# A Mamba-2 layer with a feed-forward layer: first norm by quarters of tokens, clamps on VectorE, transposes behind a first slice

### What is the reference?

```
x = x + norm(mamba(norm(x)))          # hidden x: 2 x 512 x 512
x = x + norm(ffn(norm(x)))            # silu(h1) * h3 with low-rank additions, 1376 hidden

mamba: proj = h @ in_proj_w.T  -> gate (8192), xBC (8192 + 2*8*128), dt (128 heads)
  xBC = silu(causal convolution over 4 tokens of xBC + bias)
  dt = clip(softplus(dt + dt_bias), 0.001, 100);  dA = -dt * (1 .. 128)
  per chunk of 128 tokens: cs = cumsum(dA)
    scores[l, s] = (C[l] . B[s]) * exp(cs[l] - cs[s]) for s <= l
    y = scores @ (x * dt) + (C @ state) * exp(cs) + D * x
    state = state * exp(cs[last]) + B.T @ (exp(cs[last] - cs) * dt * x)
  out = (group rms norm of y * silu(gate)) @ out_proj_w.T
```

### What does the change do?

The first sequence's norm is done in two halves of its tokens, with its transposes laid out by quarter of tokens (one bank each), and the products of a quarter's step sizes wait for that quarter alone. GpSimd puts the low part of the step-size weights between the two halves' scales. The 16 clamps of the first chunk go from ScalarE to VectorE behind the last taps; that chunk's exponentials go behind the last Silu of step 0. In step 1, the transposes of chunks 1 to 3 and the work of VectorE that hangs on them (`with_dt`, `scores`) come behind the first slice of the chunk; ScalarE does the second sequence's softplus next to the exponentials at the end of chunk 0, and the cumulative sums come before the last states of chunk 1.

```diff
+        def behind(t, c):
+            return t == 1 and c > 0
-        def ahead(c):
-            return c in (1, 2)
+        def ahead(t, c):
+            return c in (1, 2) and not behind(t, c)
...
             pool.wait_ge(s_half, 1)
-            norm_scale(("in", 0))
+            first_scale(0, s_lne0, s_lnr0)     # norm_scale of two of the four quarters
+            advance(("dt", 0, 0))
+            first_scale(1, s_lne, s_lnr)
             advance(RING[SW - 1])
...
@@ ScalarE
+            def part_high(j):
+                act.wait_ge(s_tr, j + 1)
+                act.copy(xT_h[:, 0, :, tok(j)], by_kt(bank[T_BANKS[j]])).then_inc(s_trh, 1)
...
+            first_part(1)
+            advance(("dt", 0, 0))
+            part_high(0)
+            part_high(1)
+            first_part(3)
             advance(RING[0])
-            act.wait_ge(s_less, 1)
-            for j in (2, 3):
-                act.activation(scratch(0, j), acc[:, 0, j, :], ACT.Identity, bias=less[:, j:j + 1], scale=lnr[:, 1, j:j + 1]).then_inc(s_xna, 1)
-            for kt in range(KT):
-                token_high(("in", 0), kt, bank[T_BANKS[kt]])
+            part_high(2)
+            part_high(3)
             advance(RING[SW - 1])
...
             tap_first(4)
-            clamped(0, 0, 0)
             tap_first(5)
-            clamped(0, 0, 1)
+            conv_silu(0, 3)
             tap_first(6)
-            clamped(0, 0, 2)
-            clamped(0, 0, 3)
-            decays(0, 0)
-            conv_silu(0, 3)
             conv_silu(0, 4)
             tap_first(7)
             conv_silu(0, 5)
             conv_silu(0, 6)
             conv_silu(0, 7)
+            decays(0, 0)
...
@@ ScalarE, step
                 for k in waiting:
                     conv_silu(u, k)
+                if (t, c) == (1, 0):
+                    softplus_exp(1)
                 if len(ring) <= 4 and follows is not None:
                     decays(*follows)
+                if (t, c) == (1, 0):
+                    softplus_log(1)
...
@@ VectorE
+            def first_clamps(half):
+                if half == 0:
+                    dve.wait_ge(s_cs[0], 16)
+                    dve.wait_ge(s_gs[0], 16)
+                for h in range(half * HH, (half + 1) * HH):
+                    last = dve.tensor_scalar(pm[:, 0, h, :], pm[:, 0, h, :], gs[:, 0, R_CS, h:h + 1], 0.0, ALU.subtract, ALU.min)
+                    if h % 4 == 3:
+                        last.then_inc(s_rel, 1)
...
-            stats(("in", 0), input_part)
-            first_norm()
-            for kt in range(KT):
-                token_low(("in", 0), kt, bank[T_BANKS[kt]])
+            first_stats(0)
+            first_norm(0, s_lnr0, s_xn0)
+            first_stats(1)
+            part_low(0)
+            first_norm(1, s_lnr, s_xn)
+            for j in range(1, NC):
+                part_low(j)
...
             for k in range(2, CT):
                 taps(0, k)
+            for half in range(2):
+                first_clamps(half)
...
@@ VectorE, step (the same place in TensorE's step holds turn_x)
+                        if seen == 1 and behind(t, c):
+                            with_dt(v, c)
+                            scores(v, c)
                         if seen == 2 and v is not None:
                             y_half(v, c, 0)
...
@@ TensorE
+            def turn_part(j, done, count):
+                pe.wait_ge(done, count)
+                for kt in range(KT):
+                    mm = pe.transpose(bank[T_BANKS[j]][:, tok(kt)], scratch(0, j)[:, kt * P:(kt + 1) * P], IDENT)
+                mm.then_inc(s_tr, 1)
...
                 for j in range(NC):
+                    if b == 0:
+                        if j == 2:
+                            turn_part(2, s_xn, 1)
+                            turn_part(3, s_xna, 2)
+                        pe.wait_ge(s_trl, j + 1)
                     for kt in range(KT):
...
-            for n, (j, done, count) in enumerate(((0, s_xn0, 1), (2, s_xna, 1), (1, s_xn, 1), (3, s_xna, 2))):
-                pe.wait_ge(done, count)
-                for kt in range(KT):
-                    mm = pe.transpose(bank[T_BANKS[kt]][:, tok(j)], scratch(0, j)[:, kt * P:(kt + 1) * P], IDENT)
-                    if n + 1 == NC:
-                        mm.then_inc(s_tr, 1)
-            pe.wait_ge(s_trl, KT)
+            turn_part(0, s_xn0, 1)
+            turn_part(1, s_xna, 1)
             step_products(0)
```

More of the change, by code:

```diff
@@ L164, in build @@
         s_xin1 = sem("s_xin1")
-        s_less, s_xn0, s_xna = sem("s_less"), sem("s_xn0"), sem("s_xna")
+        s_less, s_xn0, s_xna, s_lne0, s_lnr0 = sem("s_less"), sem("s_xn0"), sem("s_xna"), sem("s_lne0"), sem("s_lnr0")
         s_scr = [sem(f"s_scr{b}") for b in range(BATCH)]
@@ L260, in m_order @@
                         order += [("gram", v), ("btr", v)] if c == 0 else []
-                        order += [("xt", v, c, 0), ("xt", v, c, 1)] if not ahead(c) else []
+                        order += [("xt", v, c, 0), ("xt", v, c, 1)] if not ahead(t, c) else []
                     if c >= 2 and w is not None:
@@ L265, in m_order @@
                         order += [("st", v, c, 0), ("st", v, c, 1)]
-                        order += [("xt", v, c + 1, 0), ("xt", v, c + 1, 1)] if ahead(c + 1) else []
+                        order += [("xt", v, c + 1, 0), ("xt", v, c + 1, 1)] if ahead(t, c + 1) else []
             return order
@@ L305, in tok, with by_kt @@
             return slice(c * P, (c + 1) * P)
+        def by_kt(ap):
+            return ap[:].rearrange("p (k n) -> p k n", k=KT)
         def scratch(b, n):
@@ L571, in step, with first_scale @@
                         rstd(w, c - 2)
+            def first_scale(half, eps_done, done):
+                at = slice(2 * half, 2 * half + 2)
+                pool.wait_ge(s_mv, 2 * half + 2)
+                pool.tensor_scalar(lnr[:, 0, at], mv[:, at, 1], EPS, None, ALU.add).then_inc(eps_done, 1)
+                pool.wait_ge(eps_done, 1)
+                pool.tensor_tensor(lnr[:, 1, at], lnr[:, 0, at], half_neg[:, 0:2], ALU.pow).then_inc(done, 1)
             pool.wait_ge(s_half, 1)
-            norm_scale(("in", 0))
+            first_scale(0, s_lne0, s_lnr0)
+            advance(("dt", 0, 0))
+            first_scale(1, s_lne, s_lnr)
             advance(RING[SW - 1])
@@ L693, in decays @@
                     act.wait_ge(s_rel, 4 * pair(u, c) + 2 * h + 2)
-                    act.activation(part, part, ACT.Exp, scale=-1.0).then_inc(s_exp, 1)
+                    act.activation(part, part, ACT.Exp, scale=1.0 if (u, c) == (0, 0) else -1.0).then_inc(s_exp, 1)
             def keep_b(u):
@@ L775, in token_high, with first_part, softplus_exp, softplus_log @@
                 act.copy(xT_h[:, b, kt, :], src[:]).then_inc(s_trh, 1)
-            def softplus(b):
+            def part_high(j):
+                act.wait_ge(s_tr, j + 1)
+                act.copy(xT_h[:, 0, :, tok(j)], by_kt(bank[T_BANKS[j]])).then_inc(s_trh, 1)
+            def first_part(j):
+                act.wait_ge(s_less, 1 + j // 2)
+                act.activation(scratch(0, j), acc[:, 0, j, :], ACT.Identity, bias=less[:, j:j + 1], scale=lnr[:, 1, j:j + 1]).then_inc(s_xna, 1)
+            def softplus_exp(b):
                 act.wait_ge(s_dtc, N_DTC * b + 2)
                 act.activation(scratch(b, 2), scratch(b, 1), ACT.Exp, scale=-1.0).then_inc(s_sp, 1)
+            def softplus_log(b):
                 act.wait_ge(s_sp, 2 * b + 1)
@@ L801, in second_sizes @@
             def second_sizes(t, c, n):
-                if (t, c, n) == (1, 0, 1):
-                    softplus(1)
-                if (t, c, n) == (1, 1, 0):
+                if (t, c, n) == (1, 1, 1):
                     keep_dt(1)
@@ L814, in tap_first @@
                 advance(ahead_of(("x", 0, k)))
-            advance(RING[0])
-            act.wait_ge(s_less, 1)
-            for j in (2, 3):
-                act.activation(scratch(0, j), acc[:, 0, j, :], ACT.Identity, bias=less[:, j:j + 1], scale=lnr[:, 1, j:j + 1]).then_inc(s_xna, 1)
-            for kt in range(KT):
-                token_high(("in", 0), kt, bank[T_BANKS[kt]])
+            first_part(1)
[3 more added lines that the diff above has]
+            first_part(3)
+            advance(RING[0])
+            part_high(2)
+            part_high(3)
             advance(RING[SW - 1])
-            softplus(0)
+            softplus_exp(0)
+            softplus_log(0)
             tap_first(BLK_B)
@@ L901, in _ @@
             for j in range(NC):
-                act.wait_ge(s_less, 2 + j // 2)
+                act.wait_ge(s_less, 3 + j // 2)
                 act.activation(x_ch[:, 2, j, :], bank[3 + j][:], ACT.Identity, bias=less[:, j:j + 1], scale=lnr[:, 1, j:j + 1]).then_inc(s_scaled, 1)
@@ L1048, in step @@
                         mask_base(v)
-                    if not ahead(c):
+                    if not ahead(t, c) and not behind(t, c):
                         with_dt(v, c)
```

(46 more changed lines are left out.)

### Where does the old version spend its time?

The page is one execution under the profiler, slowest core; times in us unless marked ns, Lnnn a source line. Parts: engine busy times, 40 slices in busy tenths (PEclk is TensorE's granted clock), DMA queues, the critical chain, the costliest instruction groups (busy, mean ns, idle before and its releaser), DMA issues.

```text
span 1886.3 us, 27985 instructions
## 1 busy us (share of the span) xinstructions
PE 1808.1 (96%) x9906; PEld 1466.1 (78%) x9906; DVE 1377.9 (73%) x2141; ACT 1304.6 (69%) x2532; POOL 789.2 (42%) x611
## 2 busy tenths in 40 slices
PE   6878999999999999999999999999999998899998
PEld 5657888888878888787878788888888876678786
DVE  4678877887778778887788787868787877635432
ACT  4878777796868676867788687767877775243343
POOL 2322525353434343444444343434353524446453
PEclk9999999999999999999999999999999999899999
DMA  3336433343334333534352326343533342224252
GB/s 121 136 107 196 124 118 101 123 134 112 94 124 148 107 121 101 170 101 127 101 164 85 125 75 175 93 135 93 167 105 122 105 158 82 69 74 123 77 162 67
DMA packets 134105, 222.68 MB, mean 118 GB/s; under 512 B 11600, under 2 KB 65616, under 8 KB 125520
## 3 DMA queue, kind: packets, MB, share of 16 engines
q1 hardware_dynamic: 133968, 220.91, 37.9%
HBM read 215.62 MB, written 5.24 MB: 117 GB/s over the span
## 4 chain that ended last, share of the span: by engine, by line
PE 77%; ACT 11%; DVE 4%; issue 3%; DMA 2%; POOL 2%; SPq 1%; ACTq 0%; DVEq 0%; POOLq 0%
PE bank L1364 21%; PE bank L1366 20%; PE bank L1365 20%; PE bank L1421 5%; ACT pm L686 5%; PE bank L1431 4%; PE bank L1403 3%; PE bank L1413 3%; DMA raw<-w_stream 2%; ACT sg L716 1%; ACT sw_h L617 1%; ACT L672 1%; POOL yT_l L510 1%; ACT x_ch L667 1%; DVE x_ch L919 1%
## 5 line engine op out<-in xcount | busy, mean ns | idle before, releaser
L473 POOL TENSOR_TENSOR sw_l<-raw,sw_h 128x512 fp32r<-128x512 f32 x334 | 435.7, 1310 | 799.6 <-ACT sw_h L617 799.3
L1364 PE MATMUL bank<-xT_h,sw_h 128*128 128x512 f32 x1336 | 545.2, 408 | 3.2 <-ACT x_ch L795 2.0
L1366 PE MATMUL bank<-xT_l,sw_h 128*128 128x512 f32 x1336 | 523.1, 392 | 0.0
L1365 PE MATMUL bank<-xT_h,sw_l 128*128 128x512 f32 x1336 | 522.6, 391 | 0.0
L919 DVE SCALAR_TENSOR_TENSOR x_ch<-bank,cpar,x_ch 128x511 f32<-128x511 f32 (+2 forms) x384 | 286.8, 748 | 114.1 <-ACT x_ch L667 105.0
L686 ACT ACTIVATE pm<-pm,gs 128x128 f32<-128x128 f32 x1024 | 320.2, 394 | 0.0
L1364 PEld LDWEIGHTS bank<-xT_h,sw_h 128*128 128x128 f32 x1336 | 252.6, 189 | 65.5 <-issue 13.3
L1365 PEld LDWEIGHTS bank<-xT_h,sw_l 128*128 128x128 f32 x1336 | 252.7, 189 | 55.8 <-issue 6.9
L1366 PEld LDWEIGHTS bank<-xT_l,sw_h 128*128 128x128 f32 x1336 | 252.2, 189 | 55.0
L1364 PE MATMUL bank<-wo_h,yT_h 128*128 128x512 f32 x600 | 242.9, 405 | 16.8 <-POOL yT_l L510 12.8
L1366 PE MATMUL bank<-wo_l,yT_h 128*128 128x512 f32 x600 | 235.8, 393 | 0.0
(11 more groups left out here) (119 smaller groups left out, 2551.5 us busy)
## 6 DMA issues: line engine op xcount, KB each, us to landing
raw<-w_stream SPq DMA_DIRECT2D x352, 256.0 KB, 4.9
pm<-css SPq DMA_DIRECT2D x64, 1024.0 KB, 4.9
ebc<-ecs SPq DMA_DIRECT2D x96, 256.0 KB, 4.9
raw<-f_stream SPq DMA_DIRECT2D x91, 256.0 KB, 2.8
acc<-x_in SPq DMA_DIRECT2D x8, 256.0 KB, 4.8
gsd<-acc SPq DMA_DIRECT2D x2, 1024.0 KB, 4.9
gs<-gsd SPq DMA_DIRECT2D x16, 128.0 KB, 4.6
x_ch<-x_in SPq DMA_DIRECT2D x8, 256.0 KB, 5.5
```

What stands on the lines that cost most here:

```text
L473: pool.tensor_tensor(sw_l[:, d, :], src, sw_h[:, d, :].bitcast(fp32), ALU.subtract).then_inc(s_lo, 1)
L1364: pe.matmul(to, lh, rh, start=first, stop=False)
L1365: pe.matmul(to, ll, rh, start=False, stop=False)
L1366: return pe.matmul(to, lh, rl, start=False, stop=last)
```

### How long did it take before?

| | |
|---|---|
| time, median of 3 runs | 1889.59 us (1888.58 to 1889.63) |
| the profiled execution: time, span | 1888.1 us, 1886.3 us |
| busy over the span: PE, DVE, ACT, POOL | 96%, 73%, 69%, 42% |
| 0 to 19 us: PE, DVE, ACT busy | 3.67, 8.56, 7.22 us |
| 19 to 30 us | 11.00, 0.41, 0.43 us |
| 30 to 50 us | 20.00, 16.33, 15.50 us |
| 50 to 76 us | 21.56, 16.83, 22.71 us |
| 76 to 123 us | 35.24, 37.75, 35.70 us |
| 123 to 160 us | 27.20, 25.70, 24.43 us |
| 160 to 190 us | 30.00, 24.75, 28.61 us |

### What did the forecast say?

The prediction took TensorE to bound the kernel almost without gaps from about 160 us. It summed 3 (first norm) + 4 (end of step 0) + 4 (step 1) = 11 us to 1878.5 us, between 1871.5 and 1885.5.

### Did it help?

Run time stayed within half a per cent, down by 0.47%.

The changed kernel takes 1880.78 us, the median of 7 runs (1875.0 to 1882.72), against 1889.59 us before (7 runs, 1885.39 to 1892.8). The ratio is 0.9953 with a 95% interval of 0.9938 to 0.9968: faster by 0.47%, about 8.9 us. The profiled execution took 1881.25 us with a span of 1879.5 us.

What follows compares the result with a forecast made beforehand.

Steps and rivals of the forecast that it cites:

- 3 + 4 us from the opening: Ahead of step 1: 3 us gained at the first norm plus about 4 us at the end of step 0.
- First norm: Kernel's start: step-size products by quarters end 5 to 6 us earlier; about half comes through, 3 us.
- End of step 0: Chunk 0's transposes: Silus first and clamps on VectorE remove a 3.5 us wait and some slow matmuls, about 4 us.
- Step 1: Transposes in step 1: a slice ahead fills waits on states' banks; 4 of 9.7 us counted as gain.
- The named waits of 9.7 us on states' banks: TensorE's waits at step 1's transposes, 5.9 and 3.8 us, which a slice ahead was to fill.
- One for one behind 160 us: From about 160 us TensorE runs almost without gaps, so the opening's gain should move the end by the same amount.

Runs made afterwards that it cites:

- the opening alone: Kernel before with only the change's first norm by quarters, clamps on VectorE and Silus first; step 1 as before: 1876.13 us, ratio 0.9926.

### Why was the prediction right in its total, and wrong in two steps?

The main cause: the new opening brings the kernel to step 1 some 13 us earlier. The first slice of step 1 is done at 67.40 instead of 80.77 us, and with the opening alone (step 1 as it was) the kernel took 1876.13 us, 0.9926 of the time before. The new order of step 1 then gives about 5 us back, so that the whole change comes to 0.9953. The prediction, 1878.5 us, was 2.3 us from the measured 1880.78, but that closeness is luck, as two errors in opposite directions nearly cancelled: it expected 3 + 4 us from the opening, which alone gave about 14 us (interval 8.5 to 19.6), and 4 us gained in step 1, where about 5 were lost.

- First norm, predicted 3 us. The step was that products by quarters end 5 to 6 us earlier and that half of it is lost, as TensorE would speed up no earlier than before. The first half held: the first slice starts 6.45 us earlier. The second failed: matmuls of 128x512 go from 0.63 to 0.39 us at 26.76 us instead of 34.50, along with the work, and 7.1 us had come through by the end of step 0. With the first norm alone changed, 6.4 us came through there, and the kernel took 0.9977 of the time before, about 4.3 us (interval 1.3 to 7.4): the time alone does not exclude 3 us, the traces show the reason for it to be wrong.
- End of step 0, predicted 4 us for putting the Silus ahead of the exponentials. The mechanism was right, its reading not quite: the wait of 3.5 us ended with a later Silu, at 75.20 and not at 71.01, which the same exponentials held back by way of ScalarE's first tap of the last slice (72.06) and VectorE's taps behind it. The transposes no longer wait for Silus behind the exponentials (4.4 us of waits before, none after), and the next slice, slow before (4.05 us for its 12 matmuls), takes 2.99. The clamps, estimated at 4 us and expected behind the transposes, take 3.21 us and end just ahead of them, at 63.33, without making them wait. With Silus and clamps alone changed the kernel took 0.9970 of the time before, about 5.7 us (interval 3.0 to 8.3).
- Step 1, predicted as another 4 us gained by moving the transposes behind a slice. This failed in sign: the change loses about 5 us there (5.4 us between the traces with the new and the old order of step 1; 0.9953 against 0.9926 in time, with intervals that overlap: they leave no room for a gain of 4 us, and the size of the loss is not sharp). The named waits of 9.7 us on states' banks did vanish, but others took their place: 6.5 us in which the y products wait for scores, and 5.6 us (2.8 before) in which the state's part of y waits for VectorE to free its bank. With the second sequence's softplus and cumulative sums put back, and the transposes behind a slice as in the change, the kernel took 0.9928, as with none of the new order (0.9926): moving the transposes is worth nothing measurable.
- What the prediction left out: the cumulative sums, moved ahead of the last y products of chunk 1. They wait 4.5 us for banks that VectorE's taps free, and the y products, the next load and the weights behind it wait with them. With these sums alone put back, step 2's first y products start 4.1 us earlier than in the changed kernel (153.30 against 157.43), and the time is 0.9923 of that before (0.9911 to 0.9936). This is most of the 5.4 us. With the softplus alone put back these products stayed where they were (157.60) in the trace, while the time was 0.9933 (0.9917 to 0.9948); whether the softplus costs a part as well is not settled by the times.
- "One for one behind 160 us" held as far as it can be read: 7.8 us at step 2, 6.8 us between the spans of the two profiled executions, 8.9 us in the times. From the start of step 2's first y products to the end, the eight traced executions took 1718.0 to 1722.9 us.

The remaining 1.3 us between the opening alone (152.05) and the change with its sums put back (153.30) arise behind step 1: at the gram products that open step 2 the latter is 1.0 us ahead (140.17 against 141.19), and then it waits longer for the masked gram matrix (3.71 against 2.79 us) and its next slice is slower (4.05 us at a granted clock of 0.73 against 3.01 at 1.00). What stays open is whether that would be so in other executions, and whether the softplus costs anything.

### What carries over to other kernels?

A wait that vanishes from one line is a gain only if the engine that caused it isn't what bounds the stretch: follow what the freed engine waits for next before counting the wait. Work that needs a buffer freed late must not stand ahead of work that is ready in the program of one engine, as the sums stood ahead of the y products here; ask of each moved instruction which buffer it waits for, and who waits behind it. A start-up of TensorE that is moved earlier moved the rise of its speed with it here, and all that came behind.

### What did the runs show of the hardware?

Some gaps of TensorE in step 1 cost a second time in the clock. The busy time by stretch from 80 to 110 us (columns: stretch, its length, busy us and count of PE, PEld, DVE, ACT, POOL, granted clock, DMA share, GB/s), in the changed kernel and then with the opening alone:

```profile
80.00:110.00 30.00, 20.71 (x102) 15.65 (x101) 19.61 (x28) 22.04 (x39) 7.08 (x4) 0.77 0.21 60
```

```profile
80.00:110.00 30.00, 20.11 (x112) 14.94 (x112) 27.42 (x45) 23.76 (x43) 7.00 (x5) 0.94 0.39 116
```

TensorE stands idle for about as long in both (9.3 and 9.9 us), but the granted clock is 0.77 against 0.94, and 102 matmuls are recorded against 112. The changed kernel's slice from 92.67 to 96.77 comes behind a gap of 4.77 us and the y products that follow it; it takes 4.10 us at a granted clock of 0.72, where one at full speed takes 3.0. Not every gap does this: in the kernel before, the slice behind a gap of 3.27 us (159.56 to 162.58) takes 3.02 us at a granted clock of 1.00. The first slice of step 2 took from 3.01 us at 1.00 (the opening alone) to 5.44 us at 0.51 (with softplus and sums put back), so differences of this size between single traces can come from the clock.

VectorE's operations on two operands of SBUF are longer beside GpSimd. In the changed kernel, VectorE and then GpSimd:

```profile
89.44 3.43 DVE L993 TENSOR_TENSOR pm<-pm,cb 128x1024 f32<-128x1024 f32 x2
92.79 2.38 DVE L1167 SCALAR_TENSOR_TENSOR x_ch<-x_ch 128x512 f32<-128x512 f32 x1
```

```profile
90.09 1.70 POOL L480 TENSOR_TENSOR sw_l<-raw,sw_h 128x512 fp32r<-128x512 f32 x1 [2.26 <-ACT sw_h L634]
91.75 2.88 POOL L512 TENSOR_TENSOR xdec<-xdt,gs 128x1024 f32<-128x1024 f32 x1
```

Without such an overlap the two scores take 2.35 us, the operation of line 1167 takes 0.69, and GpSimd's `xdec` takes 1.91 (all three with the softplus put back, where they don't meet). The Trainium skill ("SBUF — State Buffer", section "SBUF: two separate sides") says that VectorE and GpSimd share a pair of ports as an exclusive lock, held for a whole instruction, which concerns VectorE operations with two SBUF inputs. The trace agrees in that the short operation ends 0.5 us behind `xdec` (95.17 and 94.63); no run here isolates it.
